# A fused recommendation tower: block sums in small steps and on GpSimd, dense inputs later, the first 32 samples divided by samples

### Which function is being tuned?

```python
e = stack([tbl_f[ids[:, f]] for f in range(32)], axis=1)         # 512 x 32 x 32
prev, outs = e, []
for W in (filter_0, filter_1):                                   # 1024x128, 4096x128
    z = einsum('bhd,bmd->bhmd', e, prev).reshape(b, h * m, d)
    prev = relu(einsum('bpd,pn->bnd', z, W[0]))
    outs.append(prev)
z = concatenate(outs, axis=1).sum(-1)                            # 512 x 256
h = concatenate([z, dense_ctx], axis=1)
h = maximum(h @ W_top1 + b_top1, 0); h = maximum(h @ W_top2 + b_top2, 0)
y = h @ W_top3
```

### What does the change do?

The two chains of a block are joined as soon as the block is done: the chain's last product is left in PSUM and added to the other chain in one 128x128 step (`add_sum`), instead of one 128x512 add per chunk. The sum over blocks and chunks goes from a VectorE reduce to three GpSimd adds (`add_parts`, at three places of an even chunk). The dense inputs are split in chunk 3, not in chunk 1. The first super is divided into chunks by samples (16 and 16) instead of by dimension, so that chunk 0 needs only gathers 0 to 3 and no sort; its transposed inputs are loaded from x_dram in two halves, in pieces of 16 bytes instead of 32, and its sums need two more patterns in `ind`. Most of the `..._AT` places move.

```diff
-CHAIN = 4 * HALF
+CHAIN = 4 * HALF + 1
+SUM = 4 * HALF
-Z1_AT = (1, 6, 10, 13)
-Z1_HI_AT = (3, 6, 10, 16)
-Z1_LO_AT = (4, 8, 11, 15)
+Z1_AT = (1, 4, 9, 14)
+Z1_HI_AT = (3, 6, 13, 16)
+Z1_LO_AT = (3, 7, 12, 17)
-Z16_LO_AT = 17
-L1_AT = (10, 13, 20, 21, 23)
-U_HI_AT = 22
+Z16_LO_AT = 18
+L1_AT = (7, 12, 15, 22, 23)
+U_HI_AT = 23
-U_LO_AT = 25
-S1_AT = {(0, 26): 0, (1, 15): 1}
+U_LO_AT = 24
+S1_AT = {(0, 27): 0, (1, 0): 1}
-SUM_AT = 13
-POS_AT = 18
-RED_AT = 20
-CLOSE_AT = 24
-S2_AT = 27
+POS_AT = 15
+PARTS_AT = (17, 23, 27)
+CLOSE_AT = 30
+S2_AT = 31
...
+            def load_xt0(e):
+                sp.dma_start(xT[:, 0, :, BLOCKS * e:BLOCKS * e + BLOCKS],
+                             x_rows(0, e, 0, [[BLOCKS, 128], [COLS, F], [1, BLOCKS]])).then_inc(xt0_loaded[e], 16)
...
-            sp.wait_ge(sorted_ready, 1)
-            write_sorted(0, 0, x0_written[0])
-            write_plain(0)
+            sp.wait_ge(gather_first[0], 16 * GATHERS // 2)
+            write_x(0, 0, gathered[:, 0, 0:COLS // 4], x0_written[0])
             sp.wait_ge(x0_written[0], 32)
             load_x0(sp, (0, 1))
-            load_xt(0)
-            write_sorted(0, 1, x0_written[1])
+            load_xt0(0)
+            sp.wait_ge(gather_first[1], 16 * GATHERS // 2)
+            write_x(0, 1, gathered[:, 0, COLS // 4:], x0_written[1])
             sp.wait_ge(x0_written[1], 32)
...
             load_x16(sp, 0, x016_loaded[1])
+            load_xt0(1)
...
+            def add_parts(S, step):
...
+                last = S == SUPERS - 1
+                if step == 0 and not last:
+                    pool.wait_ge(pos_ready, 2 * S + 2)
+                    pool.tensor_tensor(pos[:, 0, :], pos[:, 0, :], pos[:, 1, :], ALU.add).then_inc(parts_step, 1)
+                if step == 1:
...
+                    pool.tensor_tensor(pos[:, 0, 0:2 * N], pos[:, 0, 0:2 * N], pos[:, 0, 2 * N:4 * N], ALU.add)\
+                        .then_inc(parts_step, 1)
+                if step == 2:
...
+                    pool.tensor_tensor(s2_parts[:, S % 2, :], pos[:, 0, 0:N], pos[:, 0, N:2 * N], ALU.add)\
+                        .then_inc(parts_step, 1)
...
-            sort_x(0)
             act.wait_ge(x0_written[0], 32)
...
-                    if c == 1 and n == 4:
+                    if c == 3 and n == 4:
                         act.wait_ge(dense_in, 32)
...
-                    at = chain(b, j % 2)
+                    at = acc[:, b % 2, N * (j % 2):N * (j % 2) + N]
...
+                    dve.scalar_tensor_tensor(product if step == CHAIN - 2 else at, product, x_of(S, e, q, 4 * HALF + step),
+                                             before, ALU.mult, ALU.add).then_inc(d_step, 1)
+                    if step == 1 and b > 0:
+                        add_sum(b - 1)
+
+            def add_sum(b):
+                c = b // BLOCKS
+                dve.wait_ge(d_step, chain_count(b, SUM - 1))
+                wait_count(dve, pos_ready, c - 1)
+                dve.tensor_tensor(block_sum(b), last_product(b), acc[:, b % 2, 0:N], ALU.add).then_inc(d_step, 1)
...
-            def add_sums(c):
-                dve.wait_ge(d_step, chain_count(BLOCKS * (c + 1) - 1, CHAIN - 1))
-                dve.tensor_tensor(acc[:, c % 2, 0, :], acc[:, c % 2, 0, :], acc[:, c % 2, 1, :], ALU.add).then_inc(sum_ready, 1)
-            def add_parts(S, chunks):
-                dve.wait_ge(pos_ready, 2 * S + chunks)
-                wait_count(dve, s2_summed, S - 1)
-                src = pos[:, 0:chunks, :].rearrange("p e (q n) -> p n (e q)", n=N)
-                dve.tensor_reduce(s2_parts[:, S % 2, :], src, AX.X, ALU.add).then_inc(parts_ready, 1)
...
-                    pe.wait_ge(d_step, chain_count(bb, 4 * ii + 3))
+                    pe.wait_ge(d_step, chain_count(bb, SUM if ii == HALF - 1 else 4 * ii + 3))
```

More of the change, by code:

```diff
@@ L108, in chain_count @@
 def chain_count(block, step):
-    return CHAIN * block + step + 1
+    if block == BLOCKS * CHUNKS - 1 and step == SUM:
+        return CHAIN * (block + 1)
+    if step == SUM:
+        return CHAIN * (block + 1) + 2
+    if block == 0:
+        return step + 1
+    return CHAIN * block + step + (step >= 2)
 def build_cin_tower(nc, tables, ids, dense_t, w0_a, w0_b, w0_a16, w0_b16, w1, w_top1, w_top1_dense, b_top1,
@@ L127, in build_cin_tower @@
         x_plain = nc.dram_tensor("x_plain", [SUPERS, F, WIDE], F32, kind="Internal").ap()
-        ind_dram = nc.dram_tensor("ind_dram", [128, SB], F32, kind="Internal").ap()
+        ind_dram = nc.dram_tensor("ind_dram", [128, 3 * SB], F32, kind="Internal").ap()
         ids_base = sb("ids_base", [128, 2, SUPERS * GATHERS], I32)
@@ L149, in build_cin_tower @@
         t_sum = sb("t_sum", [128, 2, 2 * N])
-        acc = sb("acc", [128, 2, 2, BLOCKS * N])
+        acc = sb("acc", [128, 2, 2 * N])
+        sums = sb("sums", [128, 2, BLOCKS * N])
         pos = sb("pos", [128, 2, BLOCKS * N])
         s2_parts = sb("s2_parts", [128, 2, N])
-        ones = sb("ones", [SB, 4])
-        ind = sb("ind", [128, SB])
+        ones = sb("ones", [SB, 8])
+        ind = sb("ind", [128, 3, SB])
         w0 = sb("w0", [128, 4, N])
@@ L190, in build_cin_tower @@
         rows_ready = sem("rows_ready")
+        gather_first = [sem(f"gather_first{e}") for e in range(2)]
         gather_done = [sem(f"gather_done{p}") for p in range(2)]
@@ L202, in build_cin_tower @@
         x16_loaded = [sem(f"x16_loaded{p}") for p in range(2)]
+        xt0_loaded = [sem(f"xt0_loaded{e}") for e in range(2)]
         xt_loaded = [sem(f"xt_loaded{p}") for p in range(2)]
@@ L231, in build_cin_tower @@
         d_step = sem("d_step")
-        sum_ready = sem("sum_ready")
         pos_ready = sem("pos_ready")
-        parts_ready = sem("parts_ready")
-        last_sum = sem("last_sum")
+        parts_step = sem("parts_step")
+        parts_last = sem("parts_last")
         s2_summed = sem("s2_summed")
@@ L309, in write_plain, with write_x @@
             def write_plain(S):
-                sp.wait_ge(gather_done[S % 2], 16 * GATHERS * (S // 2 + 1))
+                sp.wait_ge(gather_done[S % 2], 16 * GATHERS * loads(S))
                 sp.dma_start(x_plain[S, :, :].rearrange("f (s c) -> (f s) c", s=4), gathered[:, S % 2, :])\
                     .then_inc(plain_written, 16)
-            def write_sorted(S, e, written):
-                src = x_sorted[:, S % 2, e, :]
+            def write_x(S, e, src, written):
                 sp.dma_start(x_dram[S, e, 0:F, :].rearrange("f (s c) -> (f s) c", s=4), src).then_inc(written, 16)
@@ L335, in load_x @@
                 load_x16(sp, S, x16_loaded[p])
+            def load_xt0(e):
+                sp.dma_start(xT[:, 0, :, BLOCKS * e:BLOCKS * e + BLOCKS],
+                             x_rows(0, e, 0, [[BLOCKS, 128], [COLS, F], [1, BLOCKS]])).then_inc(xt0_loaded[e], 16)
             def load_xt(S):
                 if S > 1:
-                    sp.wait_ge(d_step, chain_count(2 * BLOCKS * (S - 1) - 1, CHAIN - 1))
-                sp.wait_ge(plain_written, 16 * (S + 1))
+                    sp.wait_ge(d_step, chain_count(2 * BLOCKS * (S - 1) - 1, SUM))
+                sp.wait_ge(plain_written, 16 * S)
                 x = x_plain[S, :, :]
@@ L363, in _ @@
             load_x16(sp, 0, x016_loaded[1])
+            load_xt0(1)
             def move(S):
                 write_plain(S)
-                sp.wait_ge(sorted_ready, S + 1)
+                sp.wait_ge(sorted_ready, S)
                 for e in range(2):
-                    write_sorted(S, e, x_written)
+                    write_x(S, e, x_sorted[:, S % 2, e, :], x_written)
                 load_x(S)
@@ L381, in _ @@
             sp.wait_ge(ind_set, 2)
-            sp.dma_start(ind_dram, ind[:, :]).then_inc(ind_written, 16)
+            sp.dma_start(ind_dram, ind[:, :, :].rearrange("p w s -> p (w s)")).then_inc(ind_written, 16)
             sp.wait_ge(ind_written, 16)
-            diagonal = bass.AP(tensor=ind_dram.tensor, offset=ind_dram.offset, ap=[[4 * SB + 1, SB], [SB, 4]],
+            row = 3 * SB
+            diagonal = bass.AP(tensor=ind_dram.tensor, offset=ind_dram.offset, ap=[[4 * row + 1, SB], [row, 4]],
                                runtime_checks=ind_dram.runtime_checks)
-            sp.dma_start(diagonal, ones[:, :], allow_slow_non_contiguous=True).then_inc(ind_written, 16)
-            sp.wait_ge(ind_written, 32)
-            sp.dma_start(ind[:, :], ind_dram).then_inc(ind_loaded, 16)
+            sp.dma_start(diagonal, ones[:, 0:4], allow_slow_non_contiguous=True).then_inc(ind_written, 16)
+            for e in range(2):
+                for k in range(4):
+                    at = 32 * k * row + SB * (1 + e) + 8 * k + 4 * e
+                    diagonal = bass.AP(tensor=ind_dram.tensor, offset=ind_dram.offset + at, ap=[[8 * row + 1, 4], [row, 8]],
+                                       runtime_checks=ind_dram.runtime_checks)
```

(125 more changed lines are left out.)

### What does the profiler show before the change?

The page is one execution under the profiler, slowest core; times in us unless marked ns, Lnnn a source line. Parts: engine busy times, 40 slices in busy tenths (PEclk is TensorE's granted clock), DMA queues, the critical chain, the costliest instruction groups (busy, mean ns, idle before and its releaser), DMA issues.

```text
span 878.5 us, 14776 instructions
## 1 busy us (share of the span) xinstructions
PE 844.0 (96%) x3608; PEld 671.3 (76%) x3608; DVE 828.7 (94%) x2475; ACT 717.6 (82%) x2366; POOL 731.7 (83%) x646
## 2 busy tenths in 40 slices
PE   2698999999999999999999999999999999999997
PEld 2376888788788878878887878878787887888875
DVE  3388999999999999999999999999999999999975
ACT  3478888898888889888888988888898888888861
POOL 6487989888898989888998989899888989877741
PEclk9899999999999999999999999999999999999999
DMA  5890532608063260806235080623508071350000
GB/s 182 172 214 4 133 39 69 103 12 158 4 141 31 77 95 18 154 4 150 21 88 84 19 153 4 151 21 93 78 19 153 4 163 8 87 81 1 1 1 0
DMA packets 100568, 65.63 MB, mean 75 GB/s; under 512 B 75137, under 2 KB 86145, under 8 KB 96514
## 3 DMA queue, kind: packets, MB, share of 16 engines
q1 hardware_dynamic: 94274, 58.91, 34.9%
q0 software_dynamic: 4096, 2.11, 1.5%
q10 hardware_dynamic: 2112, 3.67, 1.2%
HBM read 59.40 MB, written 5.26 MB: 74 GB/s over the span
## 4 chain that ended last, share of the span: by engine, by line
PE 89%; DVE 3%; SPq 2%; DMA 2%; issue 1%; ACT 1%; POOL 1%; ACTq 0%; DVEq 0%
PE P L837 26%; PE P L840 25%; PE P L841 25%; PE acc L831 3%; PE acc L830 3%; PE acc L832 3%; DVE acc L707 1%; SPq L377 1%; POOL gathered L401 1%; PE acc L817 1%; PE x_ps L864 1%; PE acc L822 1%; ACT t L522 1%; DMA x_dram<-x_sorted 1%; DMA R<-x_dram 0%
## 5 line engine op out<-in xcount | busy, mean ns | idle before, releaser
L522 ACT ACTIVATE t<-P,xT 128x128 f32<-128x128 f32 x2048 | 582.5, 383 | 72.4 <-PE P L841 63.5
L411 POOL TENSOR_TENSOR t<-t 128x512 f32<-128x512 f32 x384 | 513.9, 1338 | 93.6 <-ACT t L522 80.6
L707 DVE SCALAR_TENSOR_TENSOR acc<-P,xT,acc 128x128 f32<-128x128 f32 x1792 | 492.6, 337 | 5.1 <-PE P L841 4.5
L837 PE MATMUL P<-w_hi,u_hi 128*128 128x512 f32 x1024 | 408.4, 399 | 9.2 <-ACT t L522 5.3
L840 PE MATMUL P<-w_lo,u_hi 128*128 128x512 f32 x1024 | 400.9, 391 | 0.0
L841 PE MATMUL P<-w_hi,u_lo 128*128 128x512 f32 x1024 | 400.0, 391 | 0.0
L837 PEld LDWEIGHTS P<-w_hi,u_hi 128*128 128x128 f32 x1024 | 192.2, 188 | 66.7 <-ACT t L522 12.4
L841 PEld LDWEIGHTS P<-w_hi,u_lo 128*128 128x128 f32 x1024 | 192.3, 188 | 42.4
L840 PEld LDWEIGHTS P<-w_lo,u_hi 128*128 128x128 f32 x1024 | 192.3, 188 | 38.8 <-issue 1.0
L401 POOL DMA_INDIRECT gathered<-tables,rows x128 | 123.7, 967 | 21.3 <-issue 7.0
L492 ACT ACTIVATE z_hi<-zb 128x512 fp32r<-128x512 f32 x120 | 72.2, 602 | 41.8 <-DVE zb L640 41.0
(11 more groups left out here) (97 smaller groups left out, 321.6 us busy)
## 6 DMA issues: line engine op xcount, KB each, us to landing
R<-x_dram SPq DMA_DIRECT2D x60, 512.0 KB, 8.6
X<-x_dram SPq DMA_DIRECT2D x136, 64.0 KB, 4.5
X<-x_dram SPq DMA_DIRECT2D x60, 128.0 KB, 2.5
w_raw<-w ACTq DMA_DIRECT2D x8, 256.0 KB, 6.0
gathered<-tables,rows POOLq DMA_INDIRECT x128, 2.4
x_dram<-x_sorted SPq DMA_DIRECT2D x32, 64.0 KB, 1.8
x_plain<-gathered SPq DMA_DIRECT2D x16, 128.0 KB, 1.7
xT<-x_plain SPq DMA_DIRECT2D x16, 128.0 KB, 11.3
```

The source lines that it names most:

```text
L411: pool.tensor_tensor(total, total, t[:, s, k, :], ALU.add).then_inc(pool_step, 1)
L522: op = act.activation(t[:, b % 2, i, N * j:N * j + N], P[:, a % A_BANKS, N * j:N * j + N], ACT.Copy, scale=x_of(S, e, q, 4 * i + j))
L707: dve.scalar_tensor_tensor(at, P[:, bank_d(d), N * j:N * j + N], x_of(S, e, q, 4 * HALF + step), before, ALU.mult, ALU.add).then_inc(d_ste ...
L837: pe.matmul(dst, hi, w1_hi[:, columns], start=True, stop=False)
```

### How long did it take before?

| what | value |
|---|---|
| time, median of 3 runs | 882.14 us (881.06 to 883.88) |
| profiled execution | 880.27 us, span 878.5 us |
| TensorE matmul busy | 844.0 us (96%) |
| VectorE busy | 828.7 us (94%) |
| GpSimd busy | 731.7 us (83%) |
| ScalarE busy | 717.6 us (82%) |
| VectorE add of the two chains, 128x512 (L713) | x31, mean 1281 ns |
| VectorE reduce over blocks, 128x1024 and one smaller (L720) | x16, mean 1947 ns |
| GpSimd add 128x512 (L411) | x384, mean 1338 ns |
| GpSimd add 128x256 (L419) | x128, mean 743 ns |
| four VectorE steps of a D tile, 128x128 each (L707) | 0.92 us together |

### What was predicted before the run?

TensorE sets the pace over most of the run, busy 439.53 of 440 us, so savings lie mainly in start, hole and tail: 882.1 - 4.6 - 3.7 - 1 - 1 = 871.8 us, range 866.5 to 877.5.

### Faster or slower?

Change in run time: +4.1%.

The changed kernel takes 918.51 us (917.84 to 918.83) beside 881.89 us before: 1.041 times the time, interval 1.039 to 1.043. The profiled execution has a span of 916.7 us against 878.5 us. The forecast was 871.8 us.

What follows compares the result with a forecast made beforehand.

Steps and rivals of the forecast that it cites:

- The way to the other side: In the steady stretch: GpSimd's 2.5 us make block totals reach VectorE late, 12 us, about 884 us; slower given 0.04.
- The start: Kernel start: four gathers instead of eight and no sort bring the first chunk's data 5.4 us sooner; 4.6 us counted.
- The hole of the dense inputs: Near 62 us: ScalarE's 3.84 us wait for the late dense weight goes, and TensorE gets back 3.7 us.
- VectorE's relief: Steady stretch: VectorE loses adds and a reduce, takes four small adds; with TensorE full this saves only 1 us.
- The tail: End of the run: VectorE, whose chain ends the run, sheds such adds and reduces, saving 1 us.

### Why was the prediction wrong?

**The main cause.** The prediction said 871.8 us and the kernel took 918.5, because one small GpSimd add came too late in GpSimd's own order. TensorE closes a super's sums after tile 30; the last add for them, 0.47 us long, stood after tile 27, behind an add of 1.28 us and a gather of 0.96 us that nobody was waiting for yet. TensorE waited about 2 us in twelve closes and 0.39 us in the last two, which have no gather in front, 25.6 us in all, and behind eleven of the waits it ran at 0.50 of its clock for some us. With that add alone put two places earlier, ahead of those two, and all work kept, the kernel took 873.1 us, no such wait was left and the clock was 1.00 from 150 us on; put two places later, it took 946.7 us with 42.7 us of waits. So the place was worth about 45 us: 3.45 us per close, on average over the 13 closes from chunk 4 to chunk 30, of which 1.94 us are wait and 1.5 us came behind it, most of that by the lower clock.

**The step that failed.** The prediction judged GpSimd by its amount: 2.5 us more per two chunks against an engine busy 381.71 of 440 us, so the idle time would absorb it. About the amount this was right: in the run with the earlier add GpSimd does all of it and TensorE is busy 439.93 of 440 us. But it did not ask who waits for the result and when. Before, VectorE's reduce had one wait of 0.2 us by TensorE behind it in the whole run; the change made the sum three steps on an engine that runs some tiles behind TensorE, and the diff shows the last step only three places ahead of the close. The way to the other side that the prediction did name, totals that reach VectorE late, has the right engine but the wrong consumer. It also left out the clock: a fall cost 1.7 us behind a wait of 2.0.

**The start, forecast at 4.6 us.** The mechanism is right, the size was off, and the rest was given back. The prediction let the first chunk's data come by four gathers instead of eight. ScalarE issued the first loads 3.5 us sooner (15.38 against 18.84): the fourth gather landed 4.95 us after its issue, amid the weight loads, and not in the 2.22 us taken from the eighth. TensorE began its first tile 2.6 us sooner, and lost that again in chunk 0: it waited 1.4 us for the second chunk's products, whose first use the change had moved from tile 10 to tile 7, and ran on at the lower clock. That this move was the reason is read from the trace; no run put it back.

**The hole of the dense inputs, forecast at 3.7 us.** The wait for the late weight went, and the stretch around it became 6.3 us shorter. But the split of the dense inputs into high and low parts, which follows the load, took VectorE 4.3 us; moved to chunk 3 it held TensorE for 4.0 us there and made that chunk 5.5 us longer. Net gain: 0.8 us. The prediction moved the wait and forgot the work behind it.

**VectorE's relief, forecast at 1 us for the whole stretch.** Once the waits are away the stretch gains more than that: 657.1 us from chunk 4 to chunk 30 in the run with the earlier add, against 661.6 before, 4.5 us. So a TensorE that is busy 439.5 of 440 us still had some time to give. How much of it is VectorE's relief, and how much the new places of the other small pieces, no run shows. The tail, from chunk 30 to the end, was forecast at 1 us and gave 1.8.

So it is luck that 871.8 us lies near what the kernel takes with the add in time (873.1): the start and the dense inputs gave less than forecast, the steady stretch and the tail more.

### What carries over to other kernels?

When work moves to another engine, compare not only its busy share but the places: find the instruction that consumes the result, the place of the producer in its engine's order, and how far that engine runs behind the consumer. A short instruction that another engine waits for goes ahead of long ones that nobody waits for yet. And where TensorE is the engine that sets the pace, price a wait with the slow matmuls that may stand behind it: here 25.2 us of waits cost 44.9 us.

### What did the runs show of the hardware?

- A wait of 2.0 to 2.3 us, with some 50 us of full work before it, was mostly followed by a fall of TensorE's granted clock from 1.00 to 0.50 (2.4 to 1.2 GHz): eight matmuls of 512 columns started 0.43 us apart instead of 0.23, and the fall cost 1.7 us. The Trainium skill, page "TensorE: Matmul & The Clock Gate", section "HAM oscillation — how this bites in real kernels", describes a loop that pays the lower clock again after every wait. The trace agrees for eleven of the fourteen waits in this kernel.
- The length of the wait alone did not decide it. One wait of 2.06 us left the clock at 1.00, and so did one of 3.74 us in the kernel before, while with the later add two waits of 1.78 us were followed by a fall. The runs do not show what decides. The 3.74 us in TensorE's timeline, and the window behind it:

```profile
67.74 0.50 PE L837 MATMUL P<-w_hi,u_hi 128*128 128x512 f32 x1 [3.74 <-ACT t L522]
```

```profile
68.00:70.00 2.00, 2.00 (x10) 1.57 (x10) 1.79 (x6) 2.00 (x8) 1.88 (x2) 1.00 0.08 12
```

- VectorE instructions with both inputs in SBUF took longer beside GpSimd's adds: the two steps of the dense weight's split took 1.64 and 1.96 us, with GpSimd adding all the while. In the kernel before, the first took 0.68 us, while GpSimd was gathering, and the second 1.97, when GpSimd's next add had begun. The old 128x512 add of the two chains took 0.68 to 1.55 us, while the 128x512 product with one input in PSUM kept to 0.68 to 0.70 us in all 120 cases. The Trainium skill, page "SBUF — State Buffer", section "SBUF: two separate sides", says that a VectorE instruction with two SBUF inputs and a GpSimd instruction that reads SBUF hold a shared pair of ports one at a time; the trace fits that, though no run took GpSimd away to show it. The new block sum reads one operand from PSUM and took 0.28 us in all 128 cases.
